# An attention and feed-forward layer on one core: k projected ahead of q, batch 1's work behind group 0's maxima, and zero products in score banks

### What is the reference?

```python
def attn(x, wq, wk, wv, wo):                       # x (4, 1024, 128)
    q = rope((x @ wq.T) as (b, 16 heads, s, 8)); k = rope(x @ wk); v = x @ wv
    scores = einsum('bhqd,bkd->bhqk', q, k) / sqrt(8), -inf above the diagonal
    return (softmax(scores) @ v, heads joined) @ wo.T
def ffn(x):                                        # x_prev: x one token earlier
    xr = mu_r * x + (1 - mu_r) * x_prev;  xk = mu_k * x + (1 - mu_k) * x_prev
    return sigmoid(xr @ W_r.T) * (square(relu(xk @ W_k.T)) @ W_v.T)
x = x + layernorm(attn(layernorm(x)))
x = x + layernorm(ffn(layernorm(x)))
```

### What does the change do?

In every batch k and v are projected before q. In batch 0 the products of "q_sel" wait for each split part of q on its own, not for all of them. Batch 1's load of x no longer waits for a maximum, but its transposes wait for maximum 16 of group 0, its second statistics are listed behind maximum 23 (the last), and its projections behind the join of group 0. The load of the residual of batch 0 is listed behind the second m_load. The four steps of an m_split are one entry of the list. Zero products may also go into a free score bank, and their number is counted with a time of 430 ns each (twice 215) up to 6.5 us of the plan and 215 ns after. Several estimated durations and scheduling constants are changed.

```diff
+def PROJ_ORDER(b):
+    return [("kv", b), ("qab", b, 0), ("qab", b, 1)]
...
-             + [("qab", b, 0), ("qab", b, 1), ("kv", b)] + [("prepare", 0)] * (b == 0),
+             + list(PROJ_ORDER(b)) + [("prepare", 0)] * (b == 0),
...
-                  [("m_join", b, g)] * h + [("m_split", b, g, h, i) for i in range(4)]
-                  + [("mT", b, g, h), ("m_load", b, g, h)]],
+                  [("m_join", b, g)] * h + [("m_split", b, g, h), ("mT", b, g, h), ("m_load", b, g, h)]],
...
-        "x_load": lambda: [("x_norm", b - 1, e[2])] + [("max", 0, 0, X1_AFTER)] * (b == 1),
-        "x_stats": lambda: [("x_load",) + own],
+        "x_load": lambda: [("x_norm", b - 1, e[2])],
+        "x_stats": lambda: [("x_load",) + own] + [("q_split", 0, r, 4) for r in range(2)] * (b == 1),
...
-        "xT": lambda: [("x_norm",) + own] + [(user, b - 1) + n for user, n in PROJECTIONS],
+        "xT": lambda: [("x_norm",) + own] + [("max", 0) + divmod(X1_AFTER, len(MAX_JOBS))] * (b == 1) + [(user, b - 1) + n for user, n in PROJECTIONS],
...
-        "xres_load": lambda: [("x1", b - 1, 1)] if b else [("q_load", 0, h, 1) for h in range(2)],
+        "xres_load": lambda: [("x1", b - 1, 1)] if b else [("m_load", 0, 0, 1)],
...
+def after(e):
+    return {("qab", 0, 1): [("q_split", 0, 0, 0)], ("kT", 0, 0): [("q_split", 0, 1, 1)],
+            ("kT", 0, 1): [("q_split", 0, 0, 3)], ("q_split", 0, 0, 2): [("q_split", 0, 1, 0)],
+            ("q_sel", 0, 1, 0): [("max", 0, 0, 5)], ("x_stats", 1, 1): [("max", 0) + divmod(STATS1_AFTER, len(MAX_JOBS))],
+            ("kv", 1): [("m_join", 0, 0)], ("qab", 1, 0): [("m_join", 0, 0)]}.get(e, [])
...
-    def idle_bank(self):
-        return not self.set_free or ("o_copy", B - 1, G - 1, 1) in self.done
+    def warm(self, gap):
+        own_bank = not self.set_free or ("o_copy", B - 1, G - 1, 1) in self.done
+        if not own_bank and (self.slots < S_RING or self.slot_free[self.slots % S_RING] > self.free["pe"] - SLOT_GAP):
+            return None
+        n, time = 0, 0.0
+        while True:
+            one = WARM if self.free["pe"] + time > COLD_END else 2 * WARM
+            if time + one > gap - (WARM_GAP if own_bank else SLOT_GAP):
+                return ("warm", self.n_warm, n, time, -1 if own_bank else self.slots) if n else None
+            n, time = n + 1, time + one
...
-DVE_LEAD, ACT_LEAD, PV_LEAD, PV_SETS, SMALL_LEAD = 1200, 1500, -500, 0, 0
+DVE_LEAD, ACT_LEAD, PV_LEAD, PV_SETS, SMALL_LEAD = 1200, 1500, -500, 100, 0
...
-AHEAD = {"act": 0, "dve": 0, "pool": 1000, "sp": 1000}
+AHEAD = {"act": 500, "dve": 0, "pool": 1000, "sp": 200}
...
-NEAR, FEED, PV_RANK, SMALL_RANK = 50, 500, 0, 350
-X_GATE, X1_AFTER = -2, 0
-WARM, WARM_GAP = 215, 300
+NEAR, FEED, PV_RANK, SMALL_RANK = 100, 500, 0, 350
+X_GATE, X1_AFTER, STATS1_AFTER = -2, 16, 23
+WARM, WARM_GAP, SLOT_GAP = 215, 300, 300
+COLD_END, PE_START = 6500, 1400
...
-                    for r in range(2):
-                        pe.wait_ge(q_split_steps[r], 5 * b + 5)
                     rows = slice(64 * h, 64 * h + 64)
                     for n in range(3):
+                        for r in range(2):
+                            pe.wait_ge(q_split_steps[r], 5 * b + (2, 4, 5)[n])
...
-                    split_step(nc.gpsimd, i + 1, None, None, whole, rest, parts).then_inc(m_split_steps, 1)
+                    for step in range(1, 5):
+                        if step > 1:
+                            pool.wait_ge(m_split_steps, m_split_upto((b, g, h), step - 1))
+                        split_step(nc.gpsimd, step, None, None, whole, rest, parts).then_inc(m_split_steps, 1)
```

More of the change, by code:

```diff
@@ L215, in needs @@
         if i == 0:
-            return q_rows(b, g, 0, 0) + [("m_split",) + before + (0, 1)] + [("kT", b, 0)] * (g == 0)
+            return q_rows(b, g, 0, 0) + [("m_split",) + before + (0,)] + [("kT", b, 0)] * (g == 0)
         if i == MAX_END[0] + 1:
@@ L220, in needs @@
     if kind == "m_join":
-        return [("max", b, e[2], MAX_END[1]), ("m_split",) + earlier_group(b, e[2], 2) + (1, 1)]
+        return [("max", b, e[2], MAX_END[1]), ("m_split",) + earlier_group(b, e[2], 2) + (1,)]
     if kind == "m_split":
-        g, h, i = e[2:]
-        if i:
-            return [("m_split", b, g, h, i - 1)]
+        g, h = e[2:]
         return [("m_join", b, g) if h else ("max", b, g, MAX_END[0]), ("mT",) + earlier_group(b, g, 2) + (h,)]
@@ L228, in needs @@
         g, h = e[2:]
-        return [("m_split", b, g, h, 3), ("m_load",) + earlier_group(b, g, 2) + (h,)]
+        return [("m_split", b, g, h), ("m_load",) + earlier_group(b, g, 2) + (h,)]
     if kind == "m_load":
@@ L311, in steps @@
     if kind == "k_split":
-        return [("pool", (250, 600, 250, 450, 350)[e[2]], 80)]
+        return [("pool", ((750, 900, 680, 880, 750) if b == 0 else (400, 550, 430, 550, 560))[e[2]], 80)]
+    if kind == "q_sel":
+        return [("pe", 660 if e[2] + e[3] else 300, 200), EVICT]
+    if e == ("x_load", 0, 0) or e == ("x_load", 0, 1):
+        return [("act", 100, 4000 + 300 * e[2])]
     if kind == "warm":
-        return [("pe", WARM * e[2], 0)]
+        return [("pe", e[3], 0)]
     if kind == "q_split":
@@ L317, in steps @@
             return [("act", 520, 180)]
-        return [("dve", 620, 150)] if b == 0 and kind == "q_split" else [("pool", 1220, 80)]
+        return [("dve", (620, 0, 850, 0, 850)[e[-1]], 150)] if b == 0 else [("pool", 1220, 80)]
     share = 1.0
@@ L337 @@
     "o_copy": [("act", 480, 180), ("sp", 4 * SP_ISSUE, 2300)],
-    "m_join": [("dve", 130, 150)], "m_split": [("pool", 280, 80)],
+    "m_join": [("dve", 130, 150)], "m_split": [("pool", 1150, 80)],
     "mT": [("pe", 170, 200), ("act", 160, 180)], "m_load": [("sp", 2.4 * SP_ISSUE, 2300)],
@@ L345 @@
     "g_exp": [EVICT], "g_ln": [EVICT], "g_sum": [("pool", 1270, 80)], "g_out": [EVICT],
-    "kv": [("pe", 1800, 250), ("dve", 600, 150)], "kT": [("pe", 400, 200), EVICT], "q_sel": [("pe", 800, 200), EVICT], "qab": [("pe", 1800, 250), ("dve", 1200, 150)],
+    "kv": [("pe", 1800, 250), ("dve", 600, 150)], "kT": [("pe", 400, 200), EVICT], "qab": [("pe", 1800, 250), ("dve", 1200, 150)],
     "q_store": [("sp", 3 * SP_ISSUE, 3700)], "q_load": [("sp", 2 * SP_ISSUE, 4200)],
@@ L351 @@
 }
-DVE_NORM = [("dve", 850, 150)]
+DVE_NORM = [("dve", 1000, 150)]
 DVE_STEPS = {
@@ L365, in __init__ @@
         self.free = {n: 0.0 for n in ("pe", "act", "dve", "pool", "sp")}
+        self.free["pe"] = float(PE_START)
         self.done = {}
@@ L384, in ready @@
             t = max(t, self.done[n])
+        if any(n not in self.done for n in after(e)):
+            return None
         if e[0].endswith("_stats") and len(self.stats) >= LN_SLOTS:
@@ L470, in order @@
                         heads.append((max(t, now), n))
-            assert heads, [q[0] for q in queues.values() if q]
+            if not heads:
+                others = [(max(self.ready(q[0]), self.free[steps(q[0])[0][0]]), rank, q)
+                          for rank, q in enumerate(queues.values())
+                          if q and gate(q[0]) <= self.units and self.ready(q[0]) is not None]
+                e = min(others, key=lambda x: x[:2])[2].pop(0)
+                self.take(e)
+                out.append(e)
+                continue
             e = queues[self.choose(heads, queues)].pop(0)
[L473 to L476, removed]
+            if steps(e)[0][0] == "pe":
+                warm = self.warm(self.ready(e) - self.free["pe"])
+                if warm:
+                    out.append(warm)
                     self.n_warm += 1
-                    self.take(out[-1])
+                    self.take(warm)
             self.take(e)
@@ L704, in upto, with m_split_upto @@
             return each * (plan.n[kind, e] + 1)
+        def m_split_upto(half, step):
+            return 4 * plan.n["m_split", ("m_split",) + half] + step
         def upto_either(e):
@@ L1009, in do @@
                     if kt == 0 and c0 == 0:
-                        if plan.n["o_copy", ("o_copy", b, g, qh)] >= 1:
-                            pe.wait_ge(o_copied, upto("o_copy", ("o_copy", b, g, qh)) - 1)
+                        if (b, g, qh) > (0, 0, 0):
+                            pe.wait_ge(o_copied, 2 * (G * b + g) + qh)
                         if qh == 0 and g == 0:
@@ L1045, in do @@
                     ps = take_slot(e)
-                    pe.wait_ge(m_split_steps, upto("m_split", ("m_split", b, g, h, 3)))
+                    pe.wait_ge(m_split_steps, m_split_upto((b, g, h), 4))
                     nc.tensor.transpose(ps.bitcast(BF16)[0:48, 0:P], m_parts[:, g % 2, h, :], ident_bf[:, :])\
@@ L1058, in do @@
                 elif kind == "warm":
-                    if e[1] and e[1] == after_last:
+                    _, index, n, _, slot = e
+                    if index and index == after_last:
                         pe.wait_ge(o_copied, upto("o_copy", ("o_copy", B - 1, G - 1, 1)))
-                    for _ in range(e[2]):
```

(27 more changed lines are left out.)

### What did one profiled run look like?

How to read it: one execution, slowest core, us unless ns; L and a number is a source line. 1 busy time by engine, 2 the same in 40 slices (tenths; PEclk the granted TensorE clock), 3 DMA queues, 4 the chain that set the end, 5 groups by cost and what they waited for, 6 DMA issues and landing times.

```text
span 516.5 us, 13274 instructions
## 1 busy us (share of the span) xinstructions
PE 478.4 (93%) x5088; PEld 200.1 (39%) x5094; DVE 411.8 (80%) x755; ACT 398.5 (77%) x853; POOL 284.5 (55%) x462
## 2 busy tenths in 40 slices
PE   8779799999999999999999999999998999998884
PEld 3323333333334443443344343443343434433342
DVE  3679879998889898889888889898899898700586
ACT  2215268889898887989697999898989898889553
POOL 2325703145456888688647886757166977580200
PEclk9999759999999999999999999999999999999998
DMA  4192074110008302101157002010000010020001
GB/s 143 23 236 40 13 171 78 23 48 18 5 21 190 79 3 54 53 14 33 33 117 150 16 5 61 3 42 26 20 6 20 4 54 13 13 55 20 10 1 41
DMA packets 23311, 25.23 MB, mean 49 GB/s; under 512 B 3985, under 2 KB 16529, under 8 KB 23249
## 3 DMA queue, kind: packets, MB, share of 16 engines
q1 hardware_dynamic: 19552, 22.56, 18.8%
q10 hardware_dynamic: 3696, 1.84, 1.2%
HBM read 11.41 MB, written 8.39 MB: 38 GB/s over the span
## 4 chain that ended last, share of the span: by engine, by line
PE 69%; DVE 11%; ACT 8%; issue 6%; DMA 3%; POOL 1%; SPq 1%; POOLq 0%; ACTq 0%; DVEq 0%
PE out_ps L1015 27%; PE score_ps L997 16%; PE side_ps L1035 12%; DVE neg_part L1286 6%; ACT probs L1151 5%; PE score_ps L1117 3%; PE side_ps L1102 2%; ACT o_out L1158 1%; DMA xin<-x 1%; PE side_ps L1117 1%; PE side_ps L1040 1%; PE score_ps L1130 1%; DMA att<-o_out 1%; DVE neg_max L1286 1%; PE score_ps L1047 1%
## 5 line engine op out<-in xcount | busy, mean ns | idle before, releaser
L1151 ACT ACTIVATE probs<-score_ps 128x512 f32<-128x512 f32 (+2 forms) x640 | 315.7, 559 | 47.5 <-PE score_ps L997 42.7
L1286 DVE TENSOR_REDUCE neg_part<-side_ps 128x2 f32<-128x1024 f32 (+7 forms) x256 | 240.3, 985 | 28.2 <-PE side_ps L1035 25.6
L1015 PE MATMUL out_ps<-probs,v 128*32 128x256 f32 (+1 forms) x2560 | 184.5, 370 | 7.3 <-ACT o_out L1158 6.0
L997 PE MATMUL score_ps<-qs,k 51*128 51x512 bf16 (+2 forms) x640 | 141.3, 366 | 4.3 <-ACT probs L1151 3.5
L1035 PE MATMUL side_ps<-k,qs 48*128 48x512 bf16 (+7 forms) x768 | 129.7, 327 | 10.7 <-DVE neg_part L1286 5.7
L1382 POOL TENSOR_SCALAR_AFFINE_SELECT probs<-probs 128x512 f32<-128x512 f32 x128 | 80.5, 636 | 96.8 <-ACT probs L1151 90.0
L1286 DVE TENSOR_REDUCE neg_max<-side_ps 128x2 f32<-128x128 f32 (+7 forms) x128 | 91.7, 753 | 16.8 <-PE side_ps L1040 15.9
L997 PEld LDWEIGHTS score_ps<-qs,k 51*128 51x128 bf16 x640 | 42.3, 94 | 104.4 <-ACT probs L1151 72.4
L1015 PEld LDWEIGHTS out_ps<-probs,v 128*32 128x32 f32 x2560 | 54.2, 108 | 68.3 <-issue 42.9
L1035 PEld LDWEIGHTS side_ps<-k,qs 48*128 48x128 bf16 x768 | 38.8, 94 | 67.4 <-DVE neg_part L1286 29.6
L1040 PE MATMUL side_ps<-sel 64*128 64x64 bf16 x512 | 54.5, 193 | 0.0
(11 more groups left out here) (104 smaller groups left out, 460.8 us busy)
## 6 DMA issues: line engine op xcount, KB each, us to landing
qs<-q_rows_dram SPq DMA_DIRECT2D x16, 288.0 KB, 5.8
att<-o_out SPq DMA_DIRECT2D x128, 32.0 KB
q_rows_dram<-q_parts SPq DMA_DIRECT2D x8, 384.0 KB, 4.1
q_rows_dram<-q_parts SPq DMA_DIRECT2D x8, 256.0 KB, 4.6
xres<-x SPq DMA_DIRECT2D x4, 512.0 KB, 4.5
xin<-x ACTq DMA_DIRECT2D x7, 256.0 KB, 3.3
out<-xn SPq DMA_DIRECT2D x7, 256.0 KB, 2.3
qs<-q_rows_dram SPq DMA_DIRECT2D x12, 96.0 KB, 3.2
```

The costliest lines, as they stand in the source:

```text
L997: nc.tensor.matmul(take_slot(e, n * width), k[rows, b % 2, kt * P:(kt + 1) * P], queries(b, rows, g, qh, r, n, width), start=True, stop=True)\
L1015: last = nc.tensor.matmul(out_ps[32 * j:32 * j + VW, HALF - width + c0:HALF - width + c1], v[:, b % 2, kt, :], probs[:, set_of(end) % P_RI ...
L1151: nc.scalar.activation(probs[:, set_of(e) % P_RING, at:at + n * width], slot_of(e, n * width), ACT.Exp, scale=SCALE).then_inc(slot_done, 1)
L1286: nc.vector.tensor_reduce(out=dst.rearrange("p (a t) -> p a t", a=2)[:, :, t % 8], in_=pair_of(e)[:, :, 0:k1 - k0], axis=mybir.AxisListTyp ...
```

### What were the times without the change?

| | |
|---|---|
| measured time, median of three | 520.12 us |
| the profiled execution | 518.27 us, span 516.5 us |
| PE busy | 478.4 us, 93% (zero products are 33.7 us of it) |
| DVE busy | 411.8 us, 80% |
| ScalarE busy | 398.5 us, 77% |
| GpSimd busy | 284.5 us, 55% |
| chain that ended last | PE 69%, DVE 11%, ACT 8%, issue 6%, DMA 3% |
| mean granted clock of TensorE | 0.976 of full speed |

### What happened to the run time?

Run time went down by 1.2%.

The changed kernel takes 516.11 us (median of 20 runs), the kernel before 521.89 us in the same comparison. The ratio is 0.9882, 95% interval 0.9856 to 0.9908: faster by 1.2%, some 6 us. The medians are those of all runs, the ratios those of the fast runs alone. The two profiled executions differ by less, 518.27 against 515.63 us, because the one of before is near the low end of its runs (517.68 to 527.75).

A forecast was written before the change was run, and what follows sets the result against it. PE was taken to bound the kernel from about 80 us, DVE's maxima starving it before; at most 11.6 us there plus 1 to 4 in the first 40, less what DVE can't feed, taken as 10: 520.1 - 10 = 510 us, range 503 to 517.

The forecast's parts named there:

- The place and the mechanism: Almost wholly before 80 us: DVE's chain of maxima starves PE; 11 to 12 us of PE time lost from 50 to 80.
- The first maximum: DVE's first maximum, at 27.52 us before: k ahead of q and selection started on parts take 1.3 us off it.
- The join, and the second half's units: Group 0: 4.0 us of statistics, about 4 of projections mostly move behind the join, 57.78 to near 49; units 69 to 55.
- The split in one go: Behind group 0's join: with less crowded queues, it should bring the second half's units from 69 to about 55 us.
- The sum: Of 14 us, at most 11.6 from 50 to 80 plus 1 to 4 in the first 40, less DVE's limit: 10.
- PE's 11.6 lost microseconds: 50 to 80 us: 18.4 us of full-clock work in 30, some zero products; the rest lost to waits and half clock.
- The way to the other side: New constants reorder the run; PE switches and waits 6% more over 370 us, ending near 532; slower by over 2% 0.03.
- The number: Whole kernel: 510 us, range 503 to 517; faster by over 2% 0.46, within 2% 0.51, slower by over 2% 0.03.

### Why was the prediction half right?

**Main cause of the outcome.** The gain needs the new first 95 us of the list of work. With the first 95 us of before and the rest of the changed list the kernel took 521.84 us, ratio 1.0004; with the new first 95 us and the new rest it takes 516.11, ratio 0.9882. What the new start does is to end group 0 sooner: in the profiles DVE's maxima start at 23.57 instead of 27.52 us, batch 1's statistics with their 1.53 us wait for a load no longer stand in their middle, the join comes at 51.77 instead of 57.78 us, and the second half's units start at 60.65 instead of 67.54. That order holds in all kept traces: the seven kernels with a new start, whatever part of it was undone, began these units at 58.3 to 61.9 us, the three with the old start at 67.3 to 69.1. Of the 6.9 us, 3.0 are left at the first output copy of group 1 (94.01 against 97.03 us), 5.5 at the seventh copy (143.70 against 149.15) and 2.6 at the end of the two profiled executions.

Which edit of the start does it is not shown. The join came at 51.07 us with batch 1's work put back into group 0, at 49.76 with q first again, and at 50.35 with 31 zero products again: undoing one part lets the others stand in. The version with batch 1's work back took 517.68 us, ratio 0.9936, 0.54% (2.8 us) above the changed kernel, but its trace had group 1's first copy at 89.38 us, no later than the changed kernel, and lost the time behind 90 us at granted clocks of 0.64 and 0.67. It doesn't show what moving batch 1 is worth. Nor does the swap show that the rest gives nothing: with the old start, the rest of the changed list had a hole and 10 us at a granted clock of 0.53 closely behind the place where the two lists were joined, and was then faster than the old rest (30.61 us against 36.05 to the seventh copy).

**The place and the mechanism: right as far as the traces go.** The forecast said that the change acts almost wholly before 80 us, through DVE's maxima that starve PE, and that later work would mostly keep its pace. The maxima do end sooner, by 6.0 us. But behind 80 us things move both ways: 2.4 us are gained between group 1's first copy and the seventh, and 2.9 us are given back behind it (370.2 us to the end, against 367.4).

**The first maximum: right sign, wrong reason, and a term missed.** The forecast took 1.3 us off it, for k ahead of q and the selection on parts. It came 3.95 us earlier. With q first again and the selection waiting for all parts, and the rest of the change kept, the first maximum was at 23.33 us, no later than with k first (23.57). The term missed is that of the zero products at the start: 31 of them kept PE until 11.05 us while the normalised x was ready at 8.7, and the change makes them 16. The forecast didn't count them. Alone, on the kernel before, 16 zeros bring the first maximum to 24.58 us, 2.9 of the 3.95. Put back into the changed kernel, 31 zeros move it to 25.14. What brings the other 1.0 to 2.4 us is not shown. In time the 16 zeros alone brought nothing, 523.02 us, ratio 1.001: DVE then waited 3.98 us for batch 1's x, not 1.53, PE's granted clock was 0.64 and 0.67 from 20 to 40 us, and the join came at 59.43. The changed kernel with 31 zeros took 517.3 us, ratio 0.9926, against 0.9882, with overlapping intervals. What the early start is worth there is open.

**The join, and the second half's units: too hopeful.** Forecast were a join near 49 us and units from about 55; measured are 51.77 and 60.65. The split in one go was to shorten the way behind the join. It does stay together, but its four steps wait from 51.94 to 55.22 us behind batch 1's normalisation on GpSimd, which the change itself has put there, and end at 56.28, 4.3 us behind the join; before it was 4.3 us too (58.09 to 62.41). The units come 6.9 us earlier (from 67.54) instead of 14: the forecast took 69.10 for their start, which is a later pair on the chain of waits.

**The sum: mis-sized, 10 us against 6.** The forecast wanted nearly all of PE's 11.6 lost microseconds between 50 and 80 us. In the profiles PE's work at full clock there rises from 18.4 to 24.9 us, but 3.3 of these are zero products, so that 3.2 us of real work are won. (The forecast took some of the 18.4 for zeros; none was.) From 40 to 50 us PE's work falls from 9.65 to 6.4 us, since the granted clock is 0.66 and not 1.00. The two cancel, and what is left at 94 us is the earlier start. That half clock is not a fixed cost of the list: another kernel with the same list of work up to 94 us ran from 40 to 50 us at 1.00 and had group 1's first copy at 90.18 us. Two things were not in the sum. First, batch 1's projections had been filler in PE's hole (3.65 us of products of q alone, at 50.24 us); moved to 67, 84 and 96 us, most of them go into time that PE has full. Second, batch 1's stores of q move with them, from 65 us, where SyncE had time, to 106.24 to 113.13 us, in front of a row move that was ready at 107.8: PE is busy 7.50 of 10 us between 110 and 120, not 9.34. With that row move put ahead of the stores PE was busy 9.35 us there and the kernel took 513.06 us, ratio 0.9837. By the two ratios that is 2.3 us, over half of what the forecast had too much; as the intervals overlap, the size is not settled.

**The way to the other side: not taken, yet real.** The forecast priced a reordered rest at a loss of 22 us and saw no row for it. The new rest with the old start cost nothing (1.0004). But the old rest behind the new start took 530.2 us, ratio 1.0187: it issued batch 1's stores and loads of q in one block of 11 us in front of a row move. The two halves of a list depend on each other, through when q of batch 1 is moved.

**The number: inside the range.** 516.11 us lies within 503 to 517, near its upper end, and the speedup is 1.2%, within 2%, which had the larger chance. The forecast gain was 10 us and the measured one some 6, and the terms were off both ways: the first maximum came sooner than forecast, the join and the units later. That the time still fell into the range is in part luck.

Left open: what the zeros in score banks are worth (without them 518.47 us, ratio 0.9896, interval 0.9853 to 0.9939), k first (undone: 516.79 us, ratio 0.9907, 0.9871 to 0.9943), how the 1.2% divides among the parts, batch 1's move included, and what the new rest gives by itself.

### What carries over to other kernels?

When elementwise work is moved out of a critical group, follow everything that hangs on it: its products may have been the only filler of an idle PE, and its DMAs will be issued somewhere else on an in-order queue, perhaps in front of a small transfer that everybody waits for. Ask of each waiting engine what would end its wait next: here an earlier start by itself brought nothing, and a longer wait for a load further on stood in the same chain. Count filler apart from work before calling a hole filled. To tell a change of order from a new plan, keep one part of the list word for word and exchange the other, and look at the place where the two meet: a loss there, as in three mixes here, is not a loss of either part. And before a position in one trace is read as a gain, compare it with another execution of the same list; here the same first 95 us ended at 90.18, 94.01 and 96.43 us.

### What did the runs show of the hardware?

Zero products ahead of the first work have a price of their own: 31 products of 128x512 bf16 took 9.65 us on PE at the start, 16 took 5.79, and both kernels' first ten microseconds show a granted clock of 1.00. Later, half clock follows holes: without the zeros in score banks PE was busy 6.45 us of 10 from 50 us on at a granted clock of 0.59, and 9.53 us at 0.56 in the next ten; with them it was 7.69 at 1.00 and 8.91 at 0.83. The Trainium skill, "TensorE: Matmul & The Clock Gate", section "What's actually happening", knows two states, 1.2 and 2.4 GHz; the stretches at 0.50 and 1.00 agree, and those between are means of both. Such dips also come without a visible hole: from 164 to 168 us the changed kernel ran at 0.50, after stretches in which PE was busy 3.86 to 4.00 of 4 us; the kernel with the row move ahead, whose list differs only in the place of two entries near 106 us, did not (1.00 from 160 to 170 us). The granted clock over its 20 runs went from 0.956 to 0.985, and the time from 520.25 to 510.49 us with it.

GpSimd's steps of the k split took 0.83 and 0.97 us (a sum of 128x128, a cast of 128x384) beside DVE's sums of two operands in SBUF, and 0.45 and 0.61 us in the changed kernel, where DVE was idle:

```profile
19.16 0.83 POOL L803 TENSOR_TENSOR krot_a<-krot_a,krot_b 128x128 f32<-128x128 f32 x1 [12.88 <-DVE v L1331]
20.05 0.97 POOL L805 CAST k_parts<-krot_a 128x384 bf16<-128x384 f32 x1
```

```profile
13.27 0.45 POOL L840 TENSOR_TENSOR krot_a<-krot_a,krot_b 128x128 f32<-128x128 f32 x1 [10.21 <-DVE v L1374]
13.79 0.61 POOL L842 CAST k_parts<-krot_a 128x384 bf16<-128x384 f32 x1
```

The Trainium skill, "SBUF — State Buffer", section "SBUF: two separate sides", says that the two engines share one pair of ports, which a DVE instruction with two SBUF inputs locks against a GpSimd instruction that reads SBUF. These rows agree with it. They also show why k first gained nothing for the first maximum: k's last part was there at 16.3 us, but q's at 22.1.

Issuing is not free on a busy queue: six stores of q held SyncE for 6.89 us, 1.15 us each, where one takes 4.2 to 4.6 us to land. The Trainium skill, "DMA: Bandwidth & Descriptors", section "Issuing engines are not separate DMA queues", calls the time of issue usually small relative to the DMA itself. For one store that is a quarter here; for the six in a row, in front of a row move of 6 KB, it was 5.4 us of delay.
